# Reading four packed ranges with one register load in an edge loop

### What does this kernel compute?

```python
msg_sum = jax.ops.segment_sum(x[src], dst, num_segments=N_NODES)
cnt = jax.ops.segment_sum(jnp.ones((src.shape[0],), x.dtype), dst, num_segments=N_NODES)
aggr = msg_sum / jnp.maximum(cnt, 1.0)[:, None]
return aggr @ W_l.T + b_l + x @ W_r.T      # once (src, dst), once (dst, src)
```

### What does the change do?

Two readers take the place of one. `windows_straight` goes through all 80 windows on VectorE and TensorE. In every fourth window it reads four consecutive words of `ranges` into four registers with one load instruction, and hands them out one by one; each is unpacked by `parts` where it was before on VectorE, and right after the load's place on TensorE. Before, each window read one word, and each pair of blocks (8 windows) read its first word once more: 90 loads in each of the two engines. After, there are one single load and 20 loads of four words. ScalarE keeps the old reader.

```diff
+                def fetch_tile(eng, w):
+
+                    return list(nc.values_load_multi_w_load_instructions(par[0:1, w:w + XW], engines=[eng.engine])[1])
+
...
-                def windows(eng, work, start, read=load):
+                def windows_straight(eng, work):
+
+                    ranges, loaded = load(eng, 0), []
+                    for w in range(NW):
+                        def load_next():
+                            if w % XW == 0:
+                                loaded.extend(fetch_tile(eng, w + 1))
+                            return loaded.pop(0)
+
+                        ranges = work(w // (2 * XW), w // XW % 2, w % XW, ranges, load_next)
+
+                def windows(eng, work, start):
 
                     def pair(i):
                         ranges = load(eng, i * (2 * XW))
                         for n in range(2 * XW):
-                            ranges = work(i, n // XW, n % XW, ranges, lambda n=n: read(eng, i * (2 * XW) + (n + 1)))
+                            ranges = work(i, n // XW, n % XW, ranges, lambda n=n: load(eng, i * (2 * XW) + (n + 1)))
...
-                        windows(dve, window, T // 2, fetch)
+                        windows_straight(dve, window)
...
-                            following = load_next()
+                            following = parts(pe, load_next())
...
-                        windows(pe, window, T // 2)
+                        windows_straight(pe, window)
```

### What does the profiler show before the change?

The page is one execution under the profiler, slowest core; times in us unless marked ns, Lnnn a source line. Parts: engine busy times, 40 slices in busy tenths (PEclk is TensorE's granted clock), DMA queues, the critical chain, the costliest instruction groups (busy, mean ns, idle before and its releaser), DMA issues. The chain is left out here.

```text
span 1960.9 us, 31894 instructions
## 1 busy us (share of the span) xinstructions
PE 1709.3 (87%) x9425; PEld 1107.8 (56%) x9426; DVE 987.6 (50%) x2789; ACT 673.1 (34%) x1356; POOL 247.6 (13%) x310
## 2 busy tenths in 40 slices
PE   6888899998899999998699999999557974997998
PEld 5334455666575233336358999997343453644667
DVE  7899998976587633446002000000175755234862
ACT  3123445770144756642023444443022312201220
POOL 2000000001100029001700000002500020400002
PEclk8999999998899999996789999999688995998988
DMA  2001111238420000003241131131201002141001
GB/s 79 0 14 54 80 56 82 118 129 256 140 72 1 1 1 1 1 1 114 101 129 51 62 104 62 62 104 41 80 2 41 0 4 78 54 153 45 0 1 55
DMA packets 86146, 119.04 MB, mean 61 GB/s; under 512 B 6277, under 2 KB 72255, under 8 KB 85921
## 3 DMA queue, kind: packets, MB, share of 16 engines
q1 hardware_dynamic: 80736, 106.79, 16.0%
q0 software_dynamic: 3936, 10.37, 1.7%
q10 hardware_dynamic: 1376, 0.66, 0.1%
HBM read 70.92 MB, written 46.87 MB: 60 GB/s over the span
## 5 line engine op out<-in xcount | busy, mean ns | idle before, releaser
L735 PE MATMUL bank<-onehot_key,onehot_low 128*128 128x320 bf16 x1304 | 223.7, 302 | 27.0 <-DVE onehot_low L549 18.4
L545 DVE TENSOR_SCALAR onehot_key<-iota_keys,edge_keys 128x640 bf16<-128x640 f16 x652 | 229.6, 380 | 15.0 <-PE bank L735 9.1
L1825 ACT ACTIVATE hidden<-bank,b_cols 128x128 f32<-128x128 f32 x344 | 126.5, 368 | 177.2 <-PE bank L1762 153.8
L735 PEld LDWEIGHTS bank<-onehot_key,onehot_low 128*128 128x128 bf16 x1304 | 100.7, 98 | 137.7 <-DVE onehot_key L545 71.1
L1762 PEld LDWEIGHTS bank<-slot_columns,w 128*128 128x128 f32 x1376 | 161.9, 194 | 5.7 <-issue 3.5
L1762 PE MATMUL bank<-slot_columns,w 128*128 x1376 | 162.3, 277 | 3.2 <-issue 3.2
L1899 DVE TENSOR_TENSOR slot_columns<-bank,b_rows 128x256 f32 x43 | 18.3, 425 | 289.3 <-PE bank L1768 289.3
L1768 PE MATMUL bank<-w,hidden 128*128 128x256 f32 x688 | 155.6, 379 | 0.0
L1768 PEld LDWEIGHTS bank<-w,hidden 128*128 128x128 f32 x688 | 127.4, 190 | 15.5
L613 ACT ACTIVATE edge_low_shifted<-edge_low,window_offset 128x631 f16<-128x631 f32 x81 | 66.6, 824 | 198.2 <-DVE onehot_low L549 193.9
L549 DVE TENSOR_TENSOR onehot_low<-iota_low,edge_low_shifted 128x256 bf16<-128x256 f16 x326 | 108.9, 334 | 0.2
(11 more groups left out here) (473 smaller groups left out, 2859.8 us busy)
## 6 DMA issues: line engine op xcount, KB each, us to landing
AT_dram<-at_strip SPq DMA_DIRECT2D x20, 640.0 KB, 3.9
A_dram<-a_strips SPq DMA_DIRECT2D x20, 640.0 KB, 2.9
sg_strip<-AT_dram SPq DMA_DIRECT2D x20, 640.0 KB, 3.9
back_strip<-A_dram SPq DMA_DIRECT2D x24, 480.0 KB, 7.4
w<-in_L_ffn_W1p SPq DMA_DIRECT2D x8, 1024.0 KB, 5.2
w<-in_L_ffn_W2p SPq DMA_DIRECT2D x8, 1024.0 KB, 7.7
slot_rows<-ty_zero SPq DMA_DIRECT2D x1, 6144.0 KB, 23.9
slot_columns<-slot_rows SPq DMA_DIRECT2D x12, 512.0 KB, 8.8
```

Of the source, the lines that this page charges most:

```text
L545: dve.tensor_scalar(ohk[:, q, :], ioh[:, :], key[:, ds(chunk(n, offset, q), 1)], None, ALU.is_equal).then_inc(s_key[q], 1)
L735: last = pe.matmul(bank[2 * (x % 2) + h][:, 0:HB], ohl[q // 2][:, :, q % 2], ohk[:, q, h * HB:(h + 1) * HB], start=False, stop=q == Q - 1, ...
L1825: act.activation(hid[:, f, 0:P], bank[f % 4][:, 0:P], ACT.Gelu, bias=b1[:, ds((e + 1) * FB + f, 1)]).then_inc(s_rg, 1)
```

### How fast was the old version?

| what | us |
|---|---|
| time, median of 3 runs | 1957.63 (1955.94 to 1963.53) |
| the profiled execution's own time | 1962.7 |
| its span | 1960.9 |
| PE busy | 1709.3 (87%) |
| DVE busy | 987.6 (50%) |
| ACT busy | 673.1 (34%) |
| L735 PE MATMUL, x1304 | 223.7 |
| L545 DVE TENSOR_SCALAR, x652 | 229.6 |
| L549 DVE TENSOR_TENSOR, x326 | 108.9 |

### What did the forecast say?

It took VectorE and TensorE to bind the edge stage together, VectorE mostly leading. Savings of 7.5 us in the stretch, about 8 in the stage, were counted as 5: 1957.6 - 5 = 1952.6 us, between 1944 and 1961.

### Did it help?

Run time went up by 0.66%.

The changed kernel is slower: 1973.65 us, median of 10 runs (1968.19 to 1978.96), against 1960.26 us of the kernel before, also of 10 runs. The ratio is 1.0066, with a 95% interval of 1.0048 to 1.0084, about 13 us.

A forecast was written before the change was run, and what follows sets the result against it.

The forecast's parts named there:

- the main term: Edge stage, VectorE, between first-chunk lows and first-chunk keys: dropping the load in three groups of four wins 6.0 us.
- TensorE's load: Ahead of the forward product, whose weight loads wait 11.6 us for issue; little of that was to show in the time.
- The wide load may also be longer than a single one: Edge stage: a caveat among reasons why not all of the 8 us arrives; no size of its own.
- The way to the other side: Each further word adds 0.36 us in 20 wide loads: 22 us against 8 saved, about 1971 us; chance 0.08.
- the small term: VectorE, start of each pair of blocks: the repeated load goes, and most of 1.7 us ahead of the first-chunk lows.

### Why was the prediction wrong?

The forecast was 1952.6 us, between 1944 and 1961, 5 us faster than the kernel before. The kernel came out 13 us slower, at 1973.65 us beside 1960.26.

- The main cause of the loss is that four words are read in one place. With the same straight walk over the windows and one word read per window the kernel took 1957.17 us; with four words per load, 1973.65. That is a ratio of 0.9979 against 1.0066 to the kernel before, 17 us for the reading alone, of which the leaner walk hides about 4.

- The step that failed was the main term: "The change takes this load out of three groups in four: 6.0 us." The loads did go, and so did the gaps of those windows. What was wrong is that the remaining quarter of the loads, with four words in place of one, was left at a quarter of the old idle time, 2.0 us. In fact most one-word loads were hidden (8.0 us of issue in 22 places over 69 windows before, and only 1.4 us of that in the first windows of the blocks), and each wide one showed: 9.6 us in 16 places after, 0.60 us each. Three loads in four went, and the idle time rose by 1.6 us.

- TensorE's load was counted as without effect ("TensorE is usually the one that waits, so little of that shows"). That held for the gain: the 11.6 us ahead of the forward product vanished and brought nothing that shows. It did not hold for the wide load. In the first window of each block the weight loads of the loop waited 1.34 us or more for issue, 22.2 us in 16 places over 130 to 418 us, and VectorE's waits for TensorE's buffers rose from 9.1 to 16.0 us. With the wide load on TensorE alone the kernel took 1963.31 us and on VectorE alone 1963.08, 1.0013 and 1.0009 of the kernel before; only with both did it reach 1.0066. Before the change both engines were about 90% busy (VectorE 93.0 and 90.6, TensorE 89.2 and 92.6 of 100 us), so neither had much time to spare for a load on the other.

- "The wide load may also be longer than a single one" was said and given no price in the sum. Where nothing but the lows themselves (0.38 us) ran that could hide it, VectorE's first keys started 0.48 us after the lows with a load of one word, 0.71 with two and 1.15 with four: 0.22 us for each further word. With VectorE reading single words, TensorE's loop followed its first chunks after 0.63 us with a load of one word and 1.33 with four, 0.23 for each further word; with the wide load on both engines it was 1.74, as TensorE had then just stood idle behind VectorE's late first keys and had nothing running under which its load could start. The Trainium skill, "Runtime: NRT & Kernel Launch", section "Instruction fetch mechanics", puts a register load from HBM at about 200 ns for each register even in bulk. Here the words lay in SBUF, and the 0.22 us for each further word agrees with that figure in size and in growing with the words.

- The way to the other side that the prediction named, each further word adding 0.36 us in each of 20 wide loads, for a time of about 1971 us, is right in kind, and 1973.65 is near it. It was given 0.08. That the figure came so close is luck: it put 0.36 us on a word where the traces show 0.22, which would be 13 us in 60 further words and not 22, and it reckoned with VectorE alone and left TensorE out, where the kernel took 1963.08 us with the wide load on VectorE alone and 1973.65 only with both.

- Right was the small term: dropping the second read at the start of each pair of blocks gives something. The straight walk with one word per load came to 0.9979 (0.996 to 0.9998), some 4 us; the walk's parts weren't taken apart, so how much of this is the dropped read isn't known. The stage was put at about 115 to 418 us and ran from 53.7 to 439.9; that matters little, as 69 of its 80 windows lie in the stretch that was read.

- Still open is why both wide loads together cost 13 us when each alone costs 2 to 3, which is by itself not clear of noise. Meeting in one window is at most a part of it: it left 0.4 us more of TensorE's load bare (1.74 against 1.33) in each of the eight late blocks, but with TensorE's moved two windows later the kernel still took 1973.4 us. VectorE's idle time in 110 to 440 us, the sum over its four lines, was 25.6 us before, 28.0 with the wide load on TensorE alone, 31.6 on VectorE alone and 37.4 with both. That fits slack which one engine's loss uses up and which isn't there for the second's, but this was only argued, not tested by itself.

### What carries over to other kernels?

What a register load costs depends on where it stands, and on how many words it reads there: a short one under running work is free or nearly so, and four words joined in one place are not. Before small sequencer reads are merged, look in the trace at how many of them show any idle time at all (here 22 of 69), and price the joined one bare, on every engine that has one. In a stage where two engines are both nine tenths busy, test each engine's share alone and both together, since two small losses may come to more than their sum.

### What did the runs show of the hardware?

- With nothing running but the instruction just ahead of the load (0.37 to 0.38 us), VectorE's next instruction started 0.48 us after that one when the load read one 32-bit word from SBUF into a register, 0.71 us with two words, 1.15 with four, and 1.51 with four loads of one word. A further word in the same load took 0.22 us, a further load of its own 0.34 us. So the wide load is the cheaper way to read four words that must be read together; the loss came from reading them together at all.
- How much of a load shows depends on what the engine has running when it comes to it. On TensorE the same load of four words put 1.33 us between the weight loads on either side of it where work was still running, and 1.74 us where the engine had just waited.
- With four single loads in a row TensorE stood idle 2.22 us ahead of a loop, and its granted clock was 0.50 in 306 to 308 us, just behind it. Over 150 to 350 us this kernel had a granted clock of 0.93, and the kernel with the wide load, whose gaps there were 1.0 to 1.4 us, had 1.00. The stall was then paid twice, in waiting and in slower matmuls (321 to 322 ns against 300). How the 52 us divide between the two wasn't measured. A gap of 2.28 us left the clock at 1.00, and one of 1.42 us in the kernel with the wide load was followed by 0.50, so its length alone doesn't decide.
